# A hybrid transformer block on one core: the head, the maxima and the positions changed, and one addition of layer 1 moved from POOL to VectorE

### What is the reference?

```python
x = x + attn_a(layernorm(x))       # 16 heads of 8, causal softmax, scale 8 ** -0.5
x = x + ffn(layernorm(x))
x = x + attn_b(layernorm(x))       # the same shape, q and k rotated by position, scale 128 ** -0.5
x = x + ffn(layernorm(x))          # the same weights
...
def ffn(x):
    x_prev = x shifted by one position, 0 first
    xr = mu_r * x + (1 - mu_r) * x_prev
    xk = mu_k * x + (1 - mu_k) * x_prev
    return sigmoid(xr @ W_r.T) * (relu(xk @ W_k.T) ** 2 @ W_v.T)
```

### Which lines change?

- Maxima: one semaphore for each head. SP issues the four DMAs in the order in which pass 2 takes the heads (1, 0, 3, 2), each of the steps 0 to 3 of pass 2 waits for its own, and ACT's next copy waits for all four. `late` goes, and ACT issues none.
- Positions: `oproj` of slot 0 from step 10 to 9, `xn_t` of slot 1 from 6 to 3, the second `onat` of slot 3 from 7 to 6. On DVE `add_attn` and its statistics go from slot 1 to the end of slot 0, the first statistics from step 11 of slot 3 to 7, and their `mean_var` from slot 0 of the next turn to step 9 of slot 3. On POOL `inv_std` of unit u+2 goes to the start of slot 0, `normalise_rows` of unit u+2 from step 10 to 6, and the first `rest` of slot 1 ahead of a mask.
- Head: POOL's memsets go behind `normalise_rows` of unit 1, DVE's behind `mean_var` of unit 1; the numbers of `keep_warm` change, and the finish gets four more.
- Addition: in layer 1 (units 8 to 14) DVE adds `gated` and `x_mid` behind its gating, and POOL's `add_ffn` is left to layer 0.

The diff, without functions that only move or go (`late`, the memsets' own lines) and without repeats of a call for the other tiles:

```diff
@@ -43,6 +43,8 @@
...
+P2_HEADS = [1, 0, 3, 2]
...
@@ -52,10 +54,10 @@
...
-    [(4, "max_t", -1, 3), (8, "attn_t", -2, 0), (10, "oproj", -2, 0)],
-    [(4, "max_t", 0, 0), (6, "xn_t", 2, 0), (9, "fx_t", -2, 0), (11, "fk", -2, 0)],
+    [(4, "max_t", -1, 3), (8, "attn_t", -2, 0), (9, "oproj", -2, 0)],
+    [(3, "xn_t", 2, 0), (4, "max_t", 0, 0), (9, "fx_t", -2, 0), (11, "fk", -2, 0)],
...
-    [(2, "onat", -1, 0), (4, "max_t", 0, 2), (7, "onat", -1, 1), (9, "kproj", 2, 0), (11, "vproj", 1, 0)],
+    [(2, "onat", -1, 0), (4, "max_t", 0, 2), (6, "onat", -1, 1), (9, "kproj", 2, 0), (11, "vproj", 1, 0)],
...
@@ -331,13 +329,9 @@
...
-                for par in range(2):
-                    row = HALF * par + MAX_ROW
-                    if par and late(v, g):
-                        break
-                    for jj in range(2):
-                        src = nmax_t[6 * par + 3 * jj:6 * par + 3 * jj + PARTS, :]
-                        sp.dma_start(aug[row:row + PARTS, 0, 2 * g + jj, :], src).then_inc(max_in[g], 16)
+                for j in P2_HEADS:
+                    row, at = HALF * (j % 2) + MAX_ROW, 6 * (j % 2) + 3 * (j // 2)
+                    sp.dma_start(aug[row:row + PARTS, 0, 2 * g + j // 2, :], nmax_t[at:at + PARTS, :]).then_inc(max_in[g][j], 16)
...
@@ -396,13 +390,13 @@
...
-                        keep_warm(3)
+                        keep_warm(1)
...
-                        keep_warm(3)
+                        keep_warm(1)
...
-                    keep_warm(6)
+                    keep_warm(0)
...
-                    keep_warm(4)
+                    keep_warm(8)
                 if i == 0:
...
@@ -421,8 +415,8 @@
...
-                if i == 0:
-                    pe.wait_ge(max_in[g], due(pe, (v + 1) * (16 * 4)))
+                if i < GH:
+                    pe.wait_ge(max_in[g][P2_HEADS[i]], (v + 1) * 16)
...
@@ -592,6 +586,7 @@
...
+                keep_warm(4)
...
@@ -600,8 +595,8 @@
...
+                shared_round(UNITS - 2, "oproj", 0)
...
-                shared_round(UNITS - 2, "oproj", 0)
...
@@ -706,14 +701,10 @@
...
-                        act.wait_ge(max_in[k0], due(act, (w + 1) * (16 * 4)))
+                        for j in range(GH):
+                            act.wait_ge(max_in[k0][j], (w + 1) * 16)
...
-                    if late(v, k):
-                        act.wait_ge(taken[name], v * 4 + (k + 1))
-                        for jj in range(2):
-                            act.dma_start(aug[HALF + MAX_ROW:2 * HALF, 0, 2 * k + jj, :],
-                                          nmax_t[6 + 3 * jj:6 + 3 * jj + PARTS, :]).then_inc(max_in[k], 16)
...
@@ -773,11 +764,11 @@
                         if s == 1:
                             if i == 2:
...
+                            if i == 3:
+                                take(u + 2, "xn_t", 0)
                             if i == 4:
...
-                            if i == 6:
-                                take(u + 2, "xn_t", 0)
                             if i == 8:
...
@@ -889,6 +880,11 @@
...
+                if v == 1 and which == 0:
+                    for par in range(2):
+                        ones = slice(HALF * par + HALF // 2, HALF * (par + 1))
+                        dve.memset(aug[ones, 1, :, :].rearrange("p a n -> p (a n)").bitcast(F32), TWO_MINUS_ONES).then_inc(operands_set, 1)
...
@@ -979,6 +970,9 @@
...
+                if BATCH <= v < UNITS - 1:
+                    dve.wait_ge(taken["fv"], v + 1)
+                    dve.tensor_tensor(x_at(v + BATCH), gated[:, :], mid(v)[:, :], ALU.add).then_inc(x_ready, 1)
...
@@ -992,33 +986,32 @@
                     for i in range(STEPS):
                         row_max(u, s, i)
                         if s == 0:
-                            if i == 1:
-                                mean_var(u + 2, 0)
                             if i == 7:
                                 rotate_cos(u + 1, 1)
                                 first_normalise(u + 2, 0)
...
-                        if s == 1:
-                            if i == 0:
+                            if i == 9:
                                 add_attn(u - 2)
+                            if i == 11:
                                 stats(u - 2, 1, x_mid, 0)
...
-                            if i == 2:
+                        if s == 1:
+                            if i == 1:
                                 mean_var(u - 2, 1)
+                            if i == 5:
+                                first_rest(u + 1, 0, 0)
                             if i == 6:
-                                first_rest(u + 1, 0, 0)
-                            if i == 7:
                                 normalise(u - 2, 1, x_mid, 0)
...
                                 first_rest(u + 1, 0, 1)
                                 first_rest(u + 1, 1, 0)
-                            if i == 10:
+                            if i == 9:
                                 first_rest(u + 1, 1, 1)
                         if s == 2:
                             if i == 8:
@@ -1030,11 +1023,13 @@
                                 divide(u - 1, 0)
                             if i == 6:
                                 divide(u - 1, 1)
-                            if i == 11:
+                            if i == 7:
                                 first_stats(u + 3, 0)
...
+                            if i == 9:
+                                mean_var(u + 3, 0)
             def mix_weights():
@@ -1132,7 +1127,20 @@
-                if v == 0 and which == 0:
...
+                if v == 1 and which == 0 and t == TILES - 1:
...
@@ -1184,7 +1179,7 @@
...
-                if not active(v) or v == UNITS - 1:
+                if not active(v) or v >= BATCH:
...
@@ -1200,21 +1195,21 @@
                 for s in range(SLOTS):
                     for i in range(STEPS):
                         if s == 0:
+                            if i == 0:
+                                inv_std(u + 2, 0)
                             if i == 2:
                                 split_max(u - 1, 3)
                                 mask(u - 1, 1, 2)
                             if i == 3:
                                 mask(u - 1, 1, 3)
-                                inv_std(u + 2, 0)
                             if i == 6:
                                 mask(u - 1, 2, 0)
-                            if i == 9:
-                                mask(u - 1, 2, 1)
-                            if i == 10:
                                 normalise_rows(u + 2, 0, 0)
...
+                            if i == 9:
+                                mask(u - 1, 2, 1)
                             if i == 11:
                                 rotate(u + 1, 1)
                                 rotate(u + 1, 2)
@@ -1224,22 +1219,19 @@
                                 mask(u - 1, 2, 2)
                             if i == 3:
                                 mask(u - 1, 2, 3)
-                            if i == 4:
                                 inv_std(u - 2, 1)
                             if i == 5:
                                 normalise_rows(u - 2, 1, 0)
...
+                                rest(u + 1, 0, 0)
                             if i == 6:
                                 mask(u - 1, 3, 0)
-                                rest(u + 1, 0, 0)
-                            if i == 7:
                                 rest(u + 1, 0, 1)
                                 rest(u + 1, 1, 0)
                             if i == 9:
                                 mask(u - 1, 3, 1)
-                            if i == 10:
                                 rest(u + 1, 1, 1)
                         if s == 2:
                             if i == 2:
```

More of the change, by code:

```diff
@@ L195, in build @@
         terms_out = sem("terms_out")
-        max_in = [sem(f"max_in{g}") for g in range(GROUPS)]
+        max_in = [[sem(f"max_in{g}_{j}") for j in range(GH)] for g in range(GROUPS)]
         made = {n: sem(f"made_{n}") for n in PER_UNIT}
@@ L252, in mid @@
             return x_last if v == UNITS - 1 else x_mid
-        def late(v, g):
-            return v == UNITS - 1 and g >= 2
         def bank_before(v, name, k):
@@ L935, in first_normalise @@
                     normalise(v, 0, x_at(v), t)
-                if v == 0 and t == TILES - 1:
-                    for par in range(2):
-                        ones = slice(HALF * par + HALF // 2, HALF * (par + 1))
-                        dve.memset(aug[ones, 1, :, :].rearrange("p a n -> p (a n)").bitcast(F32), TWO_MINUS_ONES).then_inc(operands_set, 1)
             def first_rest(v, k, side):
@@ L1134, in inv_std @@
                 pool.tensor_tensor(rstd[which][:, :], ve[which][:, :], mhalf[:, :], ALU.pow).then_inc(ln_rstd[which], 1)
-                if v == 0 and which == 0:
-                    pool.memset(v_aug[:, :, :, :, :, :], 0.0).then_inc(zeroed, 1)
-                    pool.wait_ge(zeroed, 4)
-                    for par in range(2):
```

(14 more changed lines are left out.)

### What did one profiled run look like?

The page is one execution under the profiler, slowest core; times in us unless marked ns, Lnnn a source line. Parts: engine busy times, 40 slices in busy tenths (PEclk is TensorE's granted clock), DMA queues, the critical chain, the costliest instruction groups (busy, mean ns, idle before and its releaser), DMA issues.

```text
span 712.9 us, 17058 instructions
## 1 busy us (share of the span) xinstructions
PE 636.9 (89%) x5507; PEld 297.4 (42%) x5507; DVE 534.0 (75%) x2443; ACT 500.4 (70%) x1074; POOL 458.8 (64%) x850
## 2 busy tenths in 40 slices
PE   5889898989899999979798998989989799898887
PEld 2323344445444444434343443534444344444235
DVE  4298796978979797959779596887959779587512
ACT  2247877787878787767776786777767678686661
POOL 7054648474766757595976869588685866735442
PEclk9869999999999999999999998999989999999999
DMA  7531413223141413332243332234232142311031
GB/s 217 156 99 60 135 48 122 59 66 100 44 133 48 135 47 114 75 96 82 59 134 77 112 77 64 96 77 134 76 112 71 32 134 76 123 43 42 3 89 30
DMA packets 52440, 62.38 MB, mean 87 GB/s; under 512 B 5120, under 2 KB 38784, under 8 KB 52224
## 3 DMA queue, kind: packets, MB, share of 16 engines
q1 hardware_dynamic: 51512, 60.50, 28.7%
q10 hardware_dynamic: 840, 0.80, 0.3%
HBM read 29.03 MB, written 27.26 MB: 79 GB/s over the span
## 4 chain that ended last, share of the span: by engine, by line
PE 45%; POOL 23%; DVE 9%; ACT 8%; issue 7%; SPq 4%; DMA 2%; ACTq 1%; POOLq 0%; DVEq 0%
PE pv L448 12%; PE p L416 9%; DVE spill L867 5%; POOL xn L1155 5%; PE p L432 5%; PE shared L529 4%; POOL probs L1122 4%; POOL rstd L1134 3%; PE shared L476 3%; SPq L340 3%; ACT probs L664 3%; POOL qk_rot L1171 3%; POOL qk_rest L1167 3%; PE shared L496 2%; DMA aug<-nmax_t 2%
## 5 line engine op out<-in xcount | busy, mean ns | idle before, releaser
L867 DVE CUSTOM_DVE_ANT_0 spill<-p,causal 128x128 bf16<-128x128 f32 (+3 forms) x1024 | 439.5, 486 | 123.2 <-PE p L416 121.7
L664 ACT ACTIVATE probs<-p 128x512 f32<-128x512 f32 (+2 forms) x768 | 362.6, 527 | 68.0 <-PE p L432 58.8
L416 PE MATMUL p<-aug 61*128 61x128 bf16 (+3 forms) x1024 | 224.3, 311 | 19.2 <-DVE rmax L867 18.0
L432 PE MATMUL p<-aug 64*128 64x512 bf16 (+3 forms) x1024 | 220.5, 309 | 9.1 <-DMA aug<-nmax_t 4.3
L1122 POOL TENSOR_SCALAR_AFFINE_SELECT probs<-probs 128x512 f32<-128x512 f32 x256 | 164.1, 653 | 75.6 <-ACT probs L664 75.5
L448 PE MATMUL pv<-probs,v_aug 128*32 128x512 f32 (+3 forms) x2048 | 195.5, 455 | 0.0
L416 PEld LDWEIGHTS p<-aug 61*128 61x128 bf16 x1024 | 69.3, 95 | 175.3 <-DVE rmax L867 111.4
L432 PEld LDWEIGHTS p<-aug 64*128 64x128 bf16 x1024 | 71.5, 95 | 33.8 <-ACT probs L664 16.6
L867 DVE DVE_READ_ACCUMULATOR2_ANT rmax<- 128x1 f32 x1024 | 85.0, 83 | 0.0
L448 PEld LDWEIGHTS pv<-probs,v_aug 128*32 128x32 f32 x2048 | 40.9, 109 | 52.1 <-issue 35.4
L1096 POOL CAST nmax_p<-rmax 128x16 bf16<-128x16 f32 x64 | 13.7, 214 | 66.5 <-DVE rmax L867 66.0
(11 more groups left out here) (95 smaller groups left out, 672.5 us busy)
## 6 DMA issues: line engine op xcount, KB each, us to landing
aug<-terms SPq DMA_DIRECT2D x128, 192.0 KB, 3.4
terms<-parts SPq DMA_DIRECT2D x31, 384.0 KB, 2.9
terms<-parts SPq DMA_DIRECT2D x31, 256.0 KB, 3.1
qk_sw<-qk SPq DMA_DIRECT2D x16, 256.0 KB, 3.9
aug<-nmax_t SPq DMA_DIRECT2D x252, 3.0 KB
terms<-parts SPq DMA_DIRECT2D x31, 128.0 KB, 2.9
x_sb<-in_x SPq DMA_DIRECT2D x7, 256.0 KB, 7.3
out<-x_sb SPq DMA_DIRECT2D x7, 256.0 KB, 3.2
```

The source lines that it names most:

```text
L416: last = pe.matmul(out[:, n_, :], aug[row:row + MAX_ROW, 0, pair, qt * P:(qt + 1) * P], aug[row:row + MAX_ROW, 1, pair, 0:length], start=T ...
L432: last = pe.matmul(p2[:, i % RING, m * width:(m + 1) * width], aug[row:row + HALF, 1, pair, kt * P:(kt + 1) * P], aug[row:row + HALF, 0, p ...
L664: act.activation(dst, src, ACT.Exp).then_inc(exp_done, 1)
L867: last = dve.tensor_tensor_reduce(out=spill[:, g % 2, GH * P * (qt * (qt + 1) // 2) + j * length:GH * P * (qt * (qt + 1) // 2) + (j + 1) * ...
```

### How fast was the old version?

| | |
|---|---|
| profiled execution | 714.67 us |
| its span | 712.9 us, granted TensorE clock 0.958 on average |
| PE busy | 636.9 us, 89% |
| DVE busy | 534.0 us, 75% |
| ACT busy | 500.4 us, 70% |
| POOL busy | 458.8 us, 64% |
| mask, L1122 on POOL | 256 times, 0.653 us on average |
| power of `inv_std`, L1134 on POOL | 32 times, 1.034 us on average |
| `add_ffn`, L1190 on POOL | 15 times, 1.268 us on average, 42.7 us idle before them in all, for `gated` |
| `aug<-nmax_t`, L340 on SP | 252 DMAs of 3 KB |

### What did the forecast say?

PE bounds layer 0, and waits on POOL's chain add to it in layer 1. -4.8 -3.0 -2.0 -3.0 -12.2 +3.3 -1.1 = -22.8 from 714.67 gives 691.9 profiled, 692.8 median; range 683 to 704.

### Did it help?

Change in run time: -2.8%.

The changed kernel takes 694.15 us (median of four runs, 693.24 to 698.08) where the kernel before took 714.5 beside it: ratio 0.9724, 95% interval 0.9675 to 0.9772. Its profiled execution took 694.61, its span 692.74, at a mean granted clock of 0.981 instead of 0.958. So the change gained 20.35 us, where 22.8 was forecast; the 714.5 lies 1.1 under the 715.6 from which the forecast started.

What follows compares the result with a forecast made beforehand.

Steps and rivals of the forecast that it cites:

- Head: Program start: memsets behind unit 1's rows (-2.7) and fewer PE warm-up matmuls (2.15), together -4.8 us.
- Maxima and unit 15: PE waits per head's DMA, not all four: -3.0 us; ACT issues no DMAs in unit 15: -2.0.
- The sum of 695.5: Forecast total if dropping ACT's DMA issue in unit 15 cost 2.7 us, by the Trainium skill's rule.
- Layer 0: Units 2 to 6: xn_t's transposes fill PE's 1.1 us row-maximum stall, -0.6 us each, -3.0.
- Layer 1, POOL: Units 7 to 13: `normalise_rows` earlier in slot 0 starts POOL's rotations 1.74 us sooner, -12.2 in all.
- The addition: Layer 1's FFN addition on DVE delays slot 2's maxima: +0.55 us in six units, +3.3; POOL gains nothing.
- Clock: Units 10 and 12: shorter PE waits on POOL recover half of 2.2 us lost to lower granted clock, -1.1.
- the first: Rival: DVE becomes the bound in layer 1; gain only 13.3 us, 701.4 profiled, 702 median; chance 0.18.
- The second: Rival: addition covered, clock stays up, layer 0's 0.6 also comes in units 7 to 13; 684 us; chance 0.10.
- The third: Rival: 384 added waits on PE and ACT cost 0.08 us each, 31 us; 724, slower; chance 0.05.
- the fourth: Rival: POOL's rows can't start at step 6, only head and tail give, -6.5; 709 us; chance 0.07.
- The price of the shared port: DVE's new addition blocking a POOL mask costs up to 0.65 us in six units, 3.9; sum 696.7.

Runs made afterwards that it cites:

- its own run: Kernel before with six further waits per group (three on PE, three on ACT) on semaphores met long ago: 712.13 us, ratio 0.9997.
- the last kernel: Changed kernel, addition off VectorE, `oproj` at step 10, `add_attn` right behind; POOL's first-norm work out of slot 0, its statistics to slot 2, rotations up: 677.84 us, ratio 0.9496.

### Why was the prediction right or wrong, step by step?

The time came out 1.4 us over the forecast, and the gain 2.45 short of it, but not every step did so well: one had the wrong sign, and others made up for it. That the total is this near is in part luck, as the sum below shows.

- **Head** (-4.8): right in its parts, as far as the spread of the heads lets one say. The rows start at 12.45 (12.8 was forecast), the load being what is late next; the warm-ups give 2.15; first scores at 29.14 (29.5). What I left out is that unit 0 takes 1.07 longer, with 20.5 us at the lower clock instead of 13.7, so -4.1 is left.
- **Maxima and unit 15** (-3.0 and -2.0): right mechanism, and about the right size for the waits: in the run with the maxima alone PE's idle time falls by 1.6 in unit 1 and by 1.7 from unit 15 on. What the forecast left out is the clock in these two stretches, 4.5 us of PE's busy time in that pair of profiles; by its medians that run gains 5.4. Inside the whole change units 1 and 15 on show -6.6, and unit 0 can't be parted from the head's effect. PE's wait for these DMAs (4.3) has no row any more. The sum of 695.5 in the prediction is off: a cost of 2.7 in place of the -2.0 makes 697.5.
- **Layer 0** (-3.0): the step that failed, by 5.6 us. It measured +2.64. I had read PE's high busy share as "PE is the bound", filled PE's stall with xn_t, and bounded `oproj`'s earlier step by nothing gained. xn_t's move was worth nothing and `oproj`'s cost 0.5 a unit. The traces put that cost at the end of slot 0, at the hand-over between PE and VectorE: VectorE idles behind `oproj` for 0.70 before, 1.25 with `oproj` at step 9, 0.39 when its addition directly follows, and the units take 38.91, 39.43 and 38.62. In the changed kernel that idle time is 0.93, ahead of the addition; its units take 39.44 all the same, and a second idle time of 0.49 stands in slot 1, which isn't there with 1.25. So the idle time behind `oproj` alone doesn't give the unit:

```profile
180.03 0.69 DVE L951 TENSOR_TENSOR x_mid<-shared,x_sb 128x512 f32<-128x512 f32 x1 [0.93 <-PE shared L502]
...
186.16 0.56 DVE L858 CUSTOM_DVE_ANT_0 spill<-p,causal 128x384 bf16<-128x384 f32 x1 [0.49 <-PE p L410]
```

- **Layer 1, POOL** (-1.74 a unit): -1.63 in units 7 to 9, and the run with POOL's old positions takes it away. The waits went as forecast: the split maxima's 1.5 is replaced by 0.4 on ACT. The row-maximum wait, which was to fall to 0.5, is 1.1 in both layers.
- **The addition** (+0.55 a unit): +0.72, its whole duration of 0.69 and more. I gave it 0.3 of slack that did not exist. The wait of PE that I announced at step 1 of slot 3 has no row; the time shows as a longer slot 2.
- **Clock** (-1.1): units 10 and 12 lose the whole 1.0 to 1.2 by which they stood above units 11 and 13, so -2.2. That falls went with the long units is argued from the run with POOL's old positions, where they are back; runs with 40.3 us units had single ones as well, in unit 14 above all. Unit 9 of the kernel before had a granted clock of 0.96 and took 41.94 all the same, so not every fall costs time. Why unit 14 has one in some kernels and not in others stays open.
- **Rivals**: the first (VectorE the bound in layer 1) holds for slot 2 alone, at 0.72. The second is out, as the addition was not covered and layer 0's 0.6 did not come; its clock part (-2.2) did. The third is excluded by its own run, the fourth by units 7 to 9. The price of the shared port (3.9 us) did not fall due: POOL ran nothing during any of the seven additions, and each took 0.69.

As a sum of head with unit 0, maxima with unit 15, layer 0 and layer 1: -4.1 -6.6 +2.6 -12.1 = -20.2, where the forecast had -4.8 -5.0 -3.0 -10.0 = -22.8. The head gave 0.7 less than forecast and layer 0 missed by 5.6; 1.6 more in the maxima and 2.1 more in layer 1 offset part of that. A part of these two is the granted clock, for which the forecast had 1.1 in all.

### What carries over to other kernels?

A busy share of 94% does not make an engine the bound: where two engines hand tiles to one another, look at the idle time of the partner right behind a block of foreign work in the first one's order, and price a move of that block there, by a run of that one move if it can be had. Work in an in-order queue that serves a later consumer belongs where that engine waits anyway; two such moves on POOL carried most of the gain here, and moving the same work still earlier, with the rotations, brought most of a further 9.7 us. An addition moved to an engine that runs back to back in that stretch costs its full duration, however idle that engine is on average.

### What was not expected of the hardware?

In the last kernel a rotation product of VectorE took twice its time beside one of POOL. First VectorE's row, then POOL's, in slot 0 of unit 8:

```profile
330.52 1.41 DVE L963 TENSOR_TENSOR qk_rot<-qk,rope 128x512 f32<-128x512 f32 x1
```

```profile
329.00 2.37 POOL L1159 TENSOR_TENSOR qk_rest<-qk_sw,rope 128x1024 f32<-128x1024 f32 x1
331.32 1.10 POOL L1114 TENSOR_SCALAR_AFFINE_SELECT probs<-probs 128x512 f32<-128x512 f32 x1
```

The product ends at 331.93, that is 0.61 after POOL's operation gave way to the mask, about its usual 0.69; the mask in its turn took 1.10 instead of 0.64. The Trainium skill (SBUF — State Buffer, section Who interferes with whom) says that a VectorE instruction with two SBUF inputs and a POOL instruction that reads SBUF exclude one another, and that the order of issue decides who is held; the trace agrees, with 0.71 us lost here. It is close to the 0.77 by which units of layer 1 still exceed those of layer 0 in this kernel, and 0.71 of that lies in slot 0 (9.99 against 9.28), where this product stands. But the product itself, with its usual 0.69, is also work that layer 0 doesn't have; that the time lost beside POOL is the 0.77 was not tried.
